# Five of sixteen scan states weighed through a transpose on TensorE and ScalarE

### What is the reference?

```python
def step(h, inp):
    dt_l, u_l, B_l, C_l = inp
    dA = jnp.exp(dt_l[..., None] * A)
    h = h * dA + (dt_l * u_l)[..., None] * B_l[:, :, None, :]
    y = jnp.einsum('bkdn,bkn->bkd', h, C_l)
    return (h, y)
```

### What was edited?

States 7, 9, 11, 13 and 15 of every chunk but the last are "turned": VectorE scans them into Q, TensorE transposes them in eight 128x128 pieces into banks 6 and 7 (positions on partitions), ScalarE copies them back into Q scaled by C (now one number per partition), and TensorE adds them into banks 0 and 1 with the turned piece as the weights and the identity as the moving side, which turns them back. C is turned once per chunk (`turn_rows`, `copy_ct`). GpSimd weighs three states of a chunk (0, 2, 4), VectorE the eight others. EARLY is gone: all decays go to PSUM. The rows and steps of the next chunk are projected one chunk ahead, at states 0 to 5, where they were projected two chunks ahead, at states 11 to 13.

```diff
-POOL_STATES = (1, 4, 7, 10, 13, 17, 20, 23, 26, 29)
+TURNED_STATES = (7, 9, 11, 13, 15)
+POOL_STATES = (0, 2, 4, 16, 18, 20)
...
+            def is_turned(s, u):
+                return u % SN in TURNED_STATES and u // SN < KDIR * NCH - 1
...
+            def in_sbuf(s, u):
+                return s.on_pool(u) or s.is_turned(u)
...
+            def turn_rows(g):                                   # TensorE
                 e.wait_ge(S2.rows_copied, g + 1)
                 if g:
                     e.wait_ge(S2.dt_made, 2 * g)
+                for t in range(4):
+                    r = nc.tensor.transpose(bank(6)[:, ch(t, 2 * SN)], S2.R[0:2 * SN, ch(t, P)], EYE[0:2 * SN, 0:2 * SN])
+                r.then_inc(S2.ct_made, 1)
...
+                def turn(u):                                    # TensorE
+                    e.wait_ge(S.scanned, u + 1)
+                    e.wait_ge(S.dt_made, 2 * (u // SN + 2))
+                    if S.turned_by(u - 1):
+                        e.wait_ge(S.scaled, S.turned_by(u - 1))
+                    for t in range(4):
+                        for h in range(2):
+                            r = nc.tensor.transpose(bank(6 + t // 2)[:, P * (2 * (t % 2) + h):P * (2 * (t % 2) + h + 1)],
+                                                    S.Q[u % 7][:, NT * h + P * t:NT * h + P * (t + 1)], EYE)
+                    r.then_inc(S.turned, 1)
+
+                def sum_turned(u):
+                    e.wait_ge(S.scaled, S.turned_by(u))
+                    for t in range(4):
+                        for h in range(2):
+                            r = mm(bank(h)[:, ch(t, P)], S.Q[u % 7][:, ch(2 * t + h, P)], EYE, False, u % SN == SN - 1 and t == 3)
+                    r.then_inc(S.summed, 1)
...
                 for u in range(S.units):
                     g, n = u // SN, u % SN
+                    if S.is_turned(u):
+                        turn(u)
+                    if u and S.is_turned(u - 1):
+                        sum_turned(u - 1)
                     if g + 1 == KDIR * NCH:
                         project_z(n)
-                    if g + 2 < KDIR * NCH:
-                        if n == 11:
-                            for h in range(2):
-                                rows2(g + 2, h)
-                        if n == 13:
-                            for h in range(2):
-                                steps2(g + 2, h)
+                    if g + 1 < KDIR * NCH:
+                        if n == 0:
+                            for h in range(2):
+                                rows2(g + 1, h)
+                            turn_rows(g + 1)
+                            steps2(g + 1, 0)
+                        if n == 2:
+                            steps2(g + 1, 1)
+                    if not S.is_turned(u):
+                        sum_up(u)
...
+                def scale(u):                                   # ScalarE
+                    g, n = u // SN, u % SN
+                    if S.of(u)[1] < NCH - 1:
+                        e.wait_ge(S.carried, S.carried_by(u))
+                    e.wait_ge(S.turned, S.turned_by(u))
+                    for t in range(4):
+                        r = act(S.Q[u % 7][:, ch(t, 2 * P)], bank(6 + t // 2)[:, ch(t % 2, 2 * P)], ACT.Copy,
+                                scale=S.CT[g % 2][:, 2 * SN * t + SN + n:2 * SN * t + SN + n + 1])
+                    r.then_inc(S.scaled, 1)
...
                 for u in range(S.units):
                     g, n = u // SN, u % SN
-                    if u + 1 < S.units and not S.early(u + 1):
+                    if u + 1 < S.units:
                         decays(u + 1)
-                    if u + 2 < S.units and S.early(u + 2):
-                        decays(u + 2)
+                    if n == 2 and g + 1 < KDIR * NCH:
+                        split2(g + 1)
                     if n == 2 and g:
                         take_y(g - 1)
                     if g + 1 < KDIR * NCH:
-                        if n == 6:
+                        if n == 5:
                             softplus2(g + 1)
...
                     if u + 2 < S.units and S.of(u + 2)[1]:
                         seam(u + 2)
+                    if u and S.is_turned(u - 1):
+                        scale(u - 1)
                     if S.of(u)[1] < NCH - 1:
                         carry(u)
...
-                    a, b, first = S.EARLY if S.early(u) else S.long(u), S.Q[u % 7], 2 * n
-                    o = b if S.on_pool(u) else a
+                    a, b, first = S.long(u), S.Q[u % 7], 2 * n   # VectorE
+                    o = b if S.in_sbuf(u) else a
```

More of the change, by code:

```diff
@@ L274, in __init__ @@
                 s.DU = [take(w) for _ in range(2)]
-                s.EARLY = take(w)
+                s.CT = [take(4 * 2 * SN) for _ in range(2)]
                 s.R = L0S[:, 0:NT]
@@ L286, in __init__ @@
                 s.prepared = sample_sem("s2_prepared")
+                s.ct_made = sample_sem("s2_ct_made")
+                s.ct_copied = sample_sem("s2_ct_copied")
+                s.turned = sample_sem("s2_turned")
+                s.scaled = sample_sem("s2_scaled")
                 s.seamed = sample_sem("s2_seamed")
@@ L308, in weighed_by_pool, with turned_by @@
                 return sum(s.on_pool(v) for v in range(u + 1))
+            def is_turned(s, u):
+                return u % SN in TURNED_STATES and u // SN < KDIR * NCH - 1
+            def turned_by(s, u):
+                return sum(s.is_turned(v) for v in range(u + 1))
+            def in_sbuf(s, u):
+                return s.on_pool(u) or s.is_turned(u)
             def carried_by(s, u):
@@ L315, in wait_weighed @@
             def wait_weighed(s, e, u):
-                n = s.weighed_by_pool(u)
+                n, m = s.weighed_by_pool(u), s.turned_by(u)
                 if s.on_pool(u):
                     e.wait_ge(s.weighed_pool, n)
+                elif s.is_turned(u):
+                    e.wait_ge(s.scaled, m)
                 else:
-                    e.wait_ge(s.weighed_dve, u + 1 - n)
+                    e.wait_ge(s.weighed_dve, u + 1 - n - m)
             def banks(s, u):
@@ L338, in prepares @@
                 return sum(2 if v % NCH else 1 for v in range(g + 1))
-            def early(s, u):
-                return u % SN == 7
             def both(s, ap):
@@ L481, in spread_rows @@
                             for u in (2 * (i - 5), 2 * (i - 5) + 1):
-                                S.wait_weighed(e, u)
+                                if not S.is_turned(u):
+                                    S.wait_weighed(e, u)
                         load(S.CW, S.c_loaded, i - 1, SN)
@@ L488, in _ @@
                            h_reluV, spec_loaded]
-            past_layer2 = [S2.rows_ready, S2.rows_copied, S2.rows_stored, S2.dt_raw, S2.dt_made, S2.prepared, S2.seamed,
+            past_layer2 = [S2.rows_ready, S2.rows_copied, S2.rows_stored, S2.dt_raw, S2.dt_made, S2.ct_made, S2.ct_copied,
+                           S2.turned, S2.scaled, S2.prepared, S2.seamed,
                            S2.du_ready, S2.decay, S2.drive, S2.scanned, S2.carried, S2.weighed_dve, S2.weighed_pool,
@@ L886, in rows2 @@
                     .then_inc(S2.rows_ready, 1)
-            def steps2(g, h):
+            def turn_rows(g):
                 e.wait_ge(S2.rows_copied, g + 1)
@@ L892, in steps2 @@
                     e.wait_ge(S2.dt_made, 2 * g)
+                for t in range(4):
+                    r = nc.tensor.transpose(bank(6)[:, ch(t, 2 * SN)], S2.R[0:2 * SN, ch(t, P)], EYE[0:2 * SN, 0:2 * SN])
+                r.then_inc(S2.ct_made, 1)
+            def steps2(g, h):
+                if h:
+                    e.wait_ge(S2.ct_copied, g + 1)
                 at = P * (2 * (g // NCH) + h)
@@ L906, in project_z, with sum_up @@
                     mm(bank(6 + i % 2), WZS[:, ch(i % 2, P)], X[:, ch(i // 2)]).then_inc(z_proj, 1)
[L908 to L911, removed]
-                    if g + 2 < KDIR * NCH:
-                        if n == 11:
-                            for h in range(2):
-                                rows2(g + 2, h)
-                        if n == 13:
-                            for h in range(2):
-                                steps2(g + 2, h)
+                def turn(u):
[14 more added lines that the diff above has]
+                    r.then_inc(S.summed, 1)
+                def sum_up(u):
+                    n = u % SN
                     S.wait_weighed(e, u)
-                    if n == 0 and g:
-                        e.wait_ge(S.y_taken, g)
+                    if n == 0 and u:
+                        e.wait_ge(S.y_taken, u // SN)
                     for h in range(2):
@@ L924, in scan2 @@
                     r.then_inc(S.summed, 1)
+                for u in range(S.units):
+                    g, n = u // SN, u % SN
[3 more added lines that the diff above has]
+                        sum_turned(u - 1)
+                    if g + 1 == KDIR * NCH:
```

(36 more changed lines are left out.)

### What did one profiled run look like?

The page is one execution under the profiler, slowest core; times in us unless marked ns, Lnnn a source line. Parts: engine busy times, 40 slices in busy tenths (PEclk is TensorE's granted clock), DMA queues, the critical chain, the costliest instruction groups (busy, mean ns, idle before and its releaser), DMA issues. The chain is left out here.

```text
span 37580.6 us, 277449 instructions
## 1 busy us (share of the span) xinstructions
PE 29584.0 (79%) x63588; PEld 12000.3 (32%) x63588; DVE 32992.7 (88%) x21843; ACT 21764.5 (58%) x42309; POOL 28494.3 (76%) x13116
## 2 busy tenths in 40 slices
PE   7787777877778777787777877778777787777877
PEld 3232332323323233232332322323223232232322
DVE  8979889798896988979889798897988979889798
ACT  5656656566565665656656565565655656556565
POOL 6949769497694976949769497694976949769497
PEclk9898988989889898898988989889898898988989
DMA  3424434243342443424434243342433424334243
GB/s 116 158 98 158 141 115 157 98 158 140 115 158 96 158 140 115 157 98 158 141 115 158 97 159 138 117 158 97 158 139 116 158 97 158 139 117 159 97 159 138
DMA packets 1387189, 5027.94 MB, mean 134 GB/s; under 512 B 164272, under 2 KB 165816, under 8 KB 1381440
## 3 DMA queue, kind: packets, MB, share of 16 engines
q1 hardware_dynamic: 1385536, 5010.20, 38.4%
HBM read 4938.25 MB, written 71.30 MB: 133 GB/s over the span
## 5 line engine op out<-in xcount | busy, mean ns | idle before, releaser
L700 PE MATMUL PS<-WORK,CST 128*128 128x512 f32 x31424 | 16936.3, 682 | 5563.8 <-POOL WORK L607 3492.3
L596 POOL TENSOR_TENSOR WORK<-WORK,XN 128x1024 f32<-128x1024 f32 x7024 | 16447.5, 2367 | 490.1 <-ACT BIG L1130 490.1
L700 PEld LDWEIGHTS PS<-WORK,CST 128*128 128x128 f32 x31424 | 6555.4, 217 | 15766.5 <-issue 10029.5
L1130 ACT ACTIVATE PS<-WORK,AN 128x512 f32<-128x512 f32 x16384 | 10652.1, 680 | 1588.4 <-DVE WORK L1702 612.9
L1695 DVE TENSOR_TENSOR_SCAN PS<-PS,HST,WORK 128x1024 f32<-128x1024 f32 x4224 | 9890.6, 2342 | 5.6 <-ACT PS L1130 5.4
L607 POOL TENSOR_TENSOR WORK<-WORK,CWIDE 128x1024 f32<-128x1024 f32 x1296 | 3052.9, 2356 | 1044.1 <-DVE WORK L1695 1044.1
L1130 ACT ACTIVATE WORK<-HST,WORK,AT 128x1 f32<-128x1 f32 x6144 | 2332.6, 380 | 2244.6 <-POOL WORK L596 2233.5
L1695 DVE TENSOR_TENSOR_SCAN WORK<-PS,HST,WORK 128x1024 f32<-128x1024 f32 x1536 | 3596.7, 2342 | 12.1 <-ACT PS L1130 12.0
L1130 ACT ACTIVATE HST<-PS 128x2 f32<-128x2 f32 x5600 | 935.8, 167 | 4462.4 <-DVE WORK L1702 3547.8
L1702 DVE TENSOR_TENSOR WORK<-PS,WORK 128x1024 f32<-128x1024 f32 x2624 | 3214.2, 1225 | 90.4
L700 PE MATMUL PS<-QLAST,CST 128*128 128x512 f32 x4672 | 2606.7, 686 | 841.0 <-POOL QLAST L607 570.2
(11 more groups left out here) (183 smaller groups left out, 33276.8 us busy)
## 6 DMA issues: line engine op xcount, KB each, us to landing
XN<-xbc_rows SPq DMA_DIRECT2D x4096, 512.0 KB, 3.8
WORK<-xbc_rows SPq DMA_DIRECT2D x2816, 512.0 KB, 4.7
CWIDE<-xbc_rows SPq DMA_DIRECT2D x2304, 512.0 KB, 3.9
BIG<-in_spec_dram SPq DMA_DIRECT2D x32, 2048.0 KB, 12.0
X<-in_x_dram SPq DMA_DIRECT2D x68, 512.0 KB, 3.7
xbc_rows<-L0S SPq DMA_DIRECT2D x512, 64.0 KB, 3.4
out_dram<-X SPq DMA_DIRECT2D x64, 512.0 KB, 4.5
xbc_rows<-WORK SPq DMA_DIRECT2D x128, 32.0 KB, 1.6
```

What stands on the lines that cost most here:

```text
L596: nc.gpsimd.tensor_tensor(S.both(S.Q[u % 7]), S.both(S.DU[u // SN % 2]), S.wide(S.BW, u).unsqueeze(1).to_broadcast([P, 2, NT]), MUL).then_ ...
L700: return nc.tensor.matmul(o, w, r, start=start, stop=stop)
L1130: return nc.scalar.activation(o, i, f, **k)
```

### How fast was the old version?

| what | before |
|---|---|
| time, median of 3 (lowest to highest) | 37586.58 us (37572.76 to 37595.86) |
| profiled execution: time, span | 37582.62 us, 37580.6 us |
| VectorE busy | 32992.7 us, 88% of the span |
| TensorE busy | 29584.0 us, 79% |
| GpSimd busy | 28494.3 us, 76% |
| ScalarE busy | 21764.5 us, 58% |
| granted TensorE clock, mean | 0.893 of full speed |
| one layer 2 stretch (1200 to 1400 us): DVE, POOL, PE, ACT busy | 198.62, 189.90, 145.40, 124.48 of 200 us |

### What was predicted before the run?

VectorE (about 46.3 us a chunk) and GpSimd (some 47) set a 47 us floor; late decays (2) and table loads (0.5) led to 49.4, saving 4 us x 512 chunks, some 2050 us: 35,550 us, between 34,500 and 36,900.

### What happened to the run time?

Faster: a run takes 0.63% less time than it did.

The kernel takes 37348.01 us (37338.93 to 37363.72) where it took 37586.65 beside it: a ratio of 0.9937, 95% interval 0.992 to 0.9954. So it is faster, but by 239 us of the 2,050 that were forecast, and the time lies above the predicted range.

A forecast was written before the change was run, and what follows sets the result against it.

The forecast's parts named there:

- VectorE bounds, and the change takes some 7 us a chunk from it; GpSimd then stands at 47 us, so 47 is the floor: Per chunk: VectorE falls from 53.43 to about 46.3 us, GpSimd's 20 operations take some 47; gain at most some 6.4.
- TensorE's loop for a pair of states takes about 6.5 us: Turned half, TensorE: turn 1.2, wait for scaled copies 1.6, turned sum 1.9, other sum 1.8 us; VectorE's pair about 5.8.
- The first pairs hide it; the later ones make the decays late, by about 2 us a chunk: Turned half: TensorE's pair loop is hidden at first, then makes ScalarE's decays late, about 2 us a chunk.
- One price for every chunk: Whole kernel: an estimated 49.4 us a chunk, the gain of 4 us applied to all 512 chunks.
- ScalarE's steps with two table loads cost perhaps 0.5 us: ScalarE's steps per chunk: no longer behind a long scan, they cost perhaps 0.5 us.
- Against it: TensorE falls to half clock in the turned half, a pair then takes 9 us or more: Turned half: TensorE, idle during scalings, drops to half clock; chunk some 54 us, kernel about 37,900; slower given 0.09.

### Why was the prediction wrong?

The main cause: in the half of the chunk with the turned states TensorE turns a state, stands idle 1.72 us until ScalarE has scaled it, sums it, sums the next state, and only then turns again. That takes 6.36 us for two states where VectorE needs 5.78, and the loss is never made up, because the order of work ties the end of one chunk to the start of the next. With the sum of 1.72 us put into that wait, and nothing else changed, the kernel took 35179 us in place of 37348: 2,169 us, nine times what the change itself had gained (239). The mean granted clock was no higher in that run (0.954 against 0.960).

Step by step, as it was argued:

- *VectorE bounds, and the change takes some 7 us a chunk from it; GpSimd then stands at 47 us, so 47 is the floor.* Borne out. VectorE lost 6.6 us a chunk (3,360 over 512), and once TensorE's order was mended, row-wise chunks took 47.9 to 48.3 us with GpSimd busy 193.44 of 200 us.
- *TensorE's loop for a pair of states takes about 6.5 us.* Right: 6.36 (turns 1.04 for 1.2, ScalarE's four copies 1.57 for 1.6, sums 1.88 and 1.72 for 1.9 and 1.8). The 1.6 was written for 4 x 0.43, which is 1.72; TensorE's wait for the copies is 1.72 as well.
- *The first pairs hide it; the later ones make the decays late, by about 2 us a chunk.* This step failed. With the order mended, and nothing else, a row-wise chunk fell from 51.6 to 47.9 us, so the order had cost 3.7. The prediction took the loop as a small excess over VectorE's pair, to be absorbed by slack elsewhere in the chunk. There was too little: a row-wise chunk is a ring of 25.45 us of pairs, 2.92 for the last turn, scaling and save, 16.22 for GpSimd's seven operations that wait for that save, and 7.03 for the four sums that wait for GpSimd; 51.62 us against the 49.4 forecast. With the save put ahead of the scaling, the kernel took 37037 us and these chunks 50.4.
- *One price for every chunk.* A second miss. In the two column-wise directions the projection of rows takes 3.60 us on TensorE against 1.91, the addition from the image 3.6 against 1.8 and the copy of y 1.91 against 1.00 on ScalarE. Before, with the rows projected two chunks ahead, VectorE was busy 160.86 of 162 us in this stage (935 to 1097 us), so this was hidden; in the change it lies on the ring (the copy of y also delays GpSimd, which waits for a save behind it), and those chunks got slower, 54.8 us for 54.0. With all directions read row-wise the kernel took 36626 us, 722 below; how the three share in that was not tested.
- *ScalarE's steps with two table loads cost perhaps 0.5 us.* The trace shows 2.11 us of VectorE's waits there, four times as much, and yet the cost is nil: with step sizes that need no table load the kernel took 37382 us, and the wait came back over the next three states. With the order mended as well they were worth 54 us, 0.1 a chunk.
- *Against it: TensorE falls to half clock in the turned half, a pair then takes 9 us or more.* It did not fall there: over a row-wise chunk of 51.6 us the granted clock is 1.00 throughout, where it was 0.88 in the scan before. It did fall at the head of other chunks, among the sums. With the first and last chunk of each direction left out, 57 of 192 row-wise chunks have 3.4 us at half clock and take 53.3 us in place of 51.6. All 192 column-wise ones have such a stretch (0.97 over the chunk), which costs them little: with step sizes that need no table load seven have none and take 54.64 us, the others 54.66. By the prediction's own terms a pair at half clock is 2 x 4.9 + 1.6 = 11.4 us, so "9 us or more" was loose.

The Trainium skill states in "PSUM — Partial Sum Buffer", section "Engine vs sequencer instructions", that matmuls start and complete in program order and that the queues of the other compute engines are strict first in, first out. The trace agrees: after each turn TensorE sits 1.72 us, and in the last 1.25 us of the wait that ends at 1327.36 a weighed unit (done at 1326.11) stands behind the one that is not yet scaled.

### What carries over to other kernels?

When an engine hands work to another and gets it back, put independent work of the same engine into the gap before adding up its busy time: here one matmul pair of 1.72 us moved into a wait of 1.72 us was worth 5.8% of the kernel. A loop that is slower than the bounding engine's by half a microsecond is priced by following it round to where it starts again, through every engine that waits for it; only if some link of that ring has slack does the excess vanish. The longest waits of the busiest engine may be slack of such a ring: a 2.1 us wait was removed here and came back in the next three states to the hundredth.

### What did the runs show that was not expected?

TensorE's clock went up although it now waits five times a chunk. In the stretch from 1200 to 1400 us the granted clock, which has the levels 1.2 and 2.4 GHz, was 0.88 of the upper one before, 0.99 after and 1.00 with the turns first. Waits of 1.72 us left it at 1.00 over the row-wise ring. What sets off the drops that remain is open: TensorE had waited 2.41 us for GpSimd when the clock fell to half at 511.5 us, and 2.43 us at 1362.89 without a fall. The mean identity matmul (128x512) fell from 682 to 622 ns.

The eight transposes of a turn are dear one by one and cheap together: a record of 273 ns (its end is modelled), but eight in 1.04 us, so about (1.04 - 0.27) / 7 = 0.11 us apart. The Trainium skill gives, for a 128x128 transpose measured in bf16, about 390 ns alone and about 275 ns in one kernel's context ("TensorE: Matmul & The Clock Gate", section "Part 4: PE-mode transpose"). The single f32 record here is near the latter, and the spacing is less than half of it.

A wait that a row puts down to one engine can be another's: GpSimd's 5.34 us ahead of the weighing of state 0 are put down to VectorE, but when ScalarE's save alone was moved ahead, the wait became 3.03 us.
